# Two row numbers of a unit read from one cell, and the down product summed in 128 columns

## The chip, the cores and the metric

The kernel runs on one core of a Trainium2 chip. The metric is the device time of one execution in microseconds; the time before is the median of three runs, 480.02 us (478.76 to 480.81).

## What is computed

Eight graphs of 1,024 nodes with 128 features, all in float32. A graph convolution over the first 25 nodes of each graph is added to the normalized input, and then a mixture of experts works on all 8,192 tokens:

```python
x = x + gnn(layernorm(x), adj, ...)              # first 25 nodes only
xt = layernorm(x).reshape(8192, 128)
logits = xt @ Wr + br                            # 8 experts
top_p, top_idx = top_k(softmax(logits), 2)
weights = top_p / top_p.sum(-1)
xe = normalize(xt)[None] * ln_g[:, None] + ln_b[:, None]
h = gelu(einsum('end,edh->enh', xe, W1) + b1)    # 128 -> 512
y = einsum('enh,ehd->end', h, W2) + b2           # 512 -> 128
out = sum(weights * y[chosen])                   # the two chosen experts
x = x + out
```

The kernel computes only the two chosen experts of each token.

## The kernel before

Tokens are first normalized, routed, and written by POOL into a table in DRAM (`pool`), sorted by expert; a row holds a token's 128 features, each as a high and a low float16 part (`hi_part`, `lo_part`), and its number. When the counts are known, DVE makes a small table `unit_t`: for each unit of 256 rows (`UNIT`), in four rows of 128 words, the row of `pool` where it starts, and the offsets of its expert's weights and biases. There are 71 units (`NU`), eleven passes of six (`UNROLL`) and five more (`REST`). Every engine runs its own loop over the units (`unit_loop`), the first two passes as straight code, the rest as hardware loops, and the engines meet at semaphores:

- SyncE (`load`, L430): reads the unit's row into a register (L431), waits until the buffer is free (L438, six units back), and issues a transposing transfer of 256 rows (L439) to `bT`, one of six buffers. Then `load_ids` (L443) for the unit three before (`IDS_LAG`): it reads that unit's row anew (L446), waits for the store of the unit six before that one (L449), and issues the transfer of the token numbers to `kept` (L451). Units 4 to 11 also issue one padding transfer each (`pad`, L425 to L428), whose row number is a read of its own (L426). The first transfer waits in `head_sent` (L418) for POOL's writes. Both kinds of read are `value_load`, which checks the value against its bounds at run time.
- PE: `up` (L1287), 12 products of 256 columns, three for each of four parts of the 512 hidden values (high by high, high by low, low by high), into one of three `hidden` buffers in PSUM. Then `down` (L1300) of the unit two before. The stationary operand is a 128 x 128 piece of the split hidden values `hp`; the moving operand is `w2p`, in which a weight's high part and low part lie beside each other, 128 columns each. A `wide` product (L1314) takes the high part of `hp` by both, into 256 columns; a `narrow` one (L1319) takes the low part of `hp` by the high weights, added to the first 128 of those. Over four parts and two halves of the tokens that is 8 wide and 8 narrow products, each with a weight load of its own. Two PSUM banks (4 and 5) take turns.
- ACT (`gelus`, L675): four gelus (L680), then half of the float16 high part (L688).
- DVE: the other half of the high part (`first_parts`, L1070), the low part (`second_parts`, L1079), and for the unit three before two output steps: `output_first` (L1098) adds the scaled first 128 columns and the bias, `output_second` (L1105) adds the second 128 columns.
- POOL (`store`, L558): two scatters (L565) of 128 rows each into `picked`.

After the last unit the two rows of each token are fetched, weighted and added to the residual, and written out.

Of the kernel before, what the change touches and what calls it, by code (L numbers as in the profile page):

```python
# [19 lines left out]
ALU = mybir.AluOpType  # L20
# [4 lines left out]
I32 = mybir.dt.int32  # L25
# [3 lines left out]
P = 128  # L29
# [34 lines left out]
def build(nc, x, adj, gW1, gb1, gW2, gb2, fusion, Wr, br, ln_g, ln_b, W1, b1, W2, b2,  # L64
# [39 lines left out]
    with ExitStack() as ctx:  # L104
# [76 lines left out]
        of_unit = sb("of_unit", [P, 2])  # L181
        columns = sb("columns", [P, 4])
        unit_t = sb("unit_t", [1, 4, P], I32)
        unit_row, unit_w, unit_b, unit_d = (unit_t[:, i, 0:NU] for i in range(4))
        gx = sb("gx", [P, HALF, D])
        gsmall = sb("gsmall", [P, 64])
        gmean, gvar, grstd, gtmp = (gsmall[:, 2 * i:2 * i + 2] for i in range(4))
# [183 lines left out]
        def _(sp):  # L371
# [53 lines left out]
            def pad(e):  # L425
                row = sp.value_load(ct_i[0:1, e:e + 1], min_val=0, max_val=E * CAP)  # L426
                sp.dma_start(pool[bass.ds(row, UNIT), :].rearrange("(p a) w -> p (a w)", p=P), fill[:, :]  # L427
                             ).then_inc(padded, 16)  # L428

            def load(u, k, done):  # L430
                row = sp.value_load(unit_row[0:1, bass.ds(u, 1)], min_val=0, max_val=E * CAP)  # L431
                if isinstance(u, int) and u == 0:
                    head_sent()
                if isinstance(u, int) and 4 <= u < 4 + E:
                    pad(u - 4)
                if done(k, UNROLL) is not None:

                    sp.wait_ge(up_done[k], done(k, UNROLL))  # L438
                sp.dma_start_transpose(bT[:, k], pool[bass.ds(row, UNIT), 0:D].bitcast(F16)).then_inc(bT_in[k], 16)  # L439
                if done(k, IDS_LAG) is not None:  # L440
                    load_ids(u - IDS_LAG, k, IDS_LAG, done)

            def load_ids(u, k, lag, done):  # L443

                n = slot(k, lag)
                row = sp.value_load(unit_row[0:1, bass.ds(u, 1)], min_val=0, max_val=E * CAP)  # L446
                if done(k, lag + UNROLL) is not None:

                    sp.wait_ge(stored[n], done(k, lag + UNROLL, 16 * HALVES))  # L449
                with nc.allow_non_contiguous_dma(reason="one word of each row"):  # L450
                    sp.dma_start(kept[:, n, :].rearrange("p (a w) -> p a w", w=1),  # L451
                                 pool[bass.ds(row, UNIT), W_ID:W_ID + 1].bitcast(U32).rearrange("(a p) w -> p a w", p=P)
                                 ).then_inc(ids_in[n], 16)

            unit_loop(sp, load, mid=EARLY_PASSES, between=all_sent)
            for lag in range(IDS_LAG, 0, -1):
                load_ids(NU - lag, REST, lag, at_end)

            all_stored(sp)  # L460
# [246 lines left out]
        def _(ve):  # L707
# [41 lines left out]
            ve.memset(wmax[:, :], 0.0)  # L749
            ve.memset(onehot[:, :, B, :], 0.0)  # L750
            ve.wait_ge(ranks_consts, 5)
            ve.memset(e_step[:, :], 1.0)
            ve.memset(upto[:, 0:1], 0.0)
            ve.memset(before[:, 0:E], 0.0)
# [296 lines left out]
            after(ve.tensor_scalar(columns[:, 3:4], of_unit[:, 1:2], float(D), None, ALU.mult))  # L1051
            tell(ve.tensor_scalar(columns[:, 0:1], columns[:, 0:1], float(E * CAP), None, ALU.min), columns_ready)
            ve.wait_ge(columns_T, 1)
            tell(ve.tensor_copy(unit_t[0:1, :, :], bank[7][0:1, :].rearrange("p (i u) -> p i u", i=4)), table_ready)

            tell(ve.tensor_tensor(gate[:, 2, :], top[:, 1, :], top[:, 0, :], ALU.subtract), gates_in)
# [16 lines left out]
            def second_parts(k, lag, done):  # L1073

                n = slot(k, lag)

                ve.wait_ge(hi_done[n], done(k, lag))
                ve.wait_ge(halfway[n], done(k, lag, 2, 1))
                ve.scalar_tensor_tensor(hp[:, n % 3, 1, :], hidden[n % 3][:, :], scl[:, 1:2], hp[:, n % 3, 0, :],  # L1079
                                        ALU.mult, ALU.subtract).then_inc(split_done[n], 1)  # L1080

            def output(n):

                two = bank[4 + n % 2][:, :].rearrange("p (a w d) -> p a w d", a=HALVES, w=2)
                return two[:, :, 0, :], two[:, :, 1, :], ob[:, n, :, :]

            def output_first(u, k, lag, done):

                n = slot(k, lag)
                at = nc.values_load(unit_d[0:1, bass.ds(u - lag, 1)], engines=[mybir.EngineType.DVE], min_val=0,  # L1090
                                    max_val=(E - 1) * D, skip_runtime_bounds_check_because=TABLE_MIN)
                if done(k, lag + UNROLL) is not None:

                    ve.wait_ge(stored[n], done(k, lag + UNROLL, 16 * HALVES))
                ve.wait_ge(down_done[n], done(k, lag))
                first, _, to = output(n)
                bias = b2_all[:, bass.ds(at, D)].rearrange("p (a d) -> p a d", a=1).to_broadcast([P, HALVES, D])
                ve.scalar_tensor_tensor(to, first, scl[:, 4:5], bias, ALU.mult, ALU.add).then_inc(halfway[n], 1)  # L1098

            def output_second(k, lag, done):  # L1100

                n = slot(k, lag)
                ve.wait_ge(halfway[n], done(k, lag, 2))
                _, second, to = output(n)
                ve.scalar_tensor_tensor(to, second, scl[:, 4:5], to, ALU.mult, ALU.add).then_inc(evacuated[n], 1)  # L1105

            ve.wait_ge(b2_in, 16)

            def units(u, k, done):
                if done(k, 3) is not None:  # L1110
                    output_first(u, k, 3, done)
                if done(k, 1) is not None:
                    first_parts(k, 1, done)
                if done(k, 3) is not None:
                    output_second(k, 3, done)
                if done(k, 1) is not None:
                    second_parts(k, 1, done)

            unit_loop(ve, units)

            for lag in (3, 2, 1):
                output_first(NU, REST, lag, at_end)
                if lag == 3:
                    first_parts(REST, 1, at_end)
                output_second(REST, lag, at_end)
                if lag == 3:
                    second_parts(REST, 1, at_end)

# [17 lines left out]
        def _(pe):  # L1146
# [153 lines left out]
            def down(k, lag, done, w, then=None):  # L1300
# [6 lines left out]
                for c in range(HC):  # L1307
                    if c == 2 and then is not None:
                        held[then[0]] = where(then[1])
                    for a in range(HALVES):  # L1310
                        s = slice(c * UNIT + a * P, c * UNIT + (a + 1) * P)

                        def wide():
                            return pe.matmul(o[:, a * UNIT:(a + 1) * UNIT], hp[:, n % 3, 0, s],  # L1314
                                             w2p[:, bass.ds(w + 2 * c * P, 2 * P)], start=(c == 0 and a == 0),
                                             stop=(c == HC - 1 and a == HALVES - 1))

                        def narrow():
                            return pe.matmul(o[:, a * UNIT:a * UNIT + P], hp[:, n % 3, 1, s],  # L1319
                                             w2p[:, bass.ds(w + 2 * c * P, P)], start=False, stop=False)  # L1320

                        if c == 0:
                            wide()
                            narrow()
                        else:
                            narrow()
                            mm = wide()
                mm.then_inc(down_done[n], 1)

            held = {}  # L1330
# [37 lines left out]
```

## Time and profile before

| | before |
|---|---|
| median of 3 runs | 480.02 us |
| profiled execution | 479.14 us |
| its span, first to last instruction | 477.4 us |
| PE, DVE, ACT, POOL busy | 64%, 72%, 62%, 57% |
| granted TensorE clock, mean | 0.848 |

The profile is one execution. Busy shares are means over three stages with different limits: routing (to about 184 us), the units (from 184 to about 440 us), and the final sum. "PEld" is a weight load, "SPq" SyncE's own instructions (register loads, arithmetic, the issue of transfers), "issue" time in which an engine waited for nothing that the profile shows. A clock of 1.00 is 2.4 GHz, 0.50 is 1.2 GHz.

### The profile page before, as it was taken

Reading aid. Unit: us, or ns where it says so; the run is one execution under the profiler, and the core shown is the slowest. Engines: PE = TensorE matmul, PEld = TensorE weight load, DVE = VectorE, ACT = ScalarE, POOL = GpSimd, SP = SyncE. Lnnn points to the kernel's source line nnn. Section 1 sums busy time; section 2 is a strip of 40 time slices with the busy share of each in tenths; the row PEclk is TensorE's granted clock in tenths of the full one; section 3 lists DMA queues with packets and bytes.
Section 4 is the critical chain, followed back from the end, with each engine's and each line's share of the span. In section 5 each row is a group of like instructions: output and inputs, shape, how many; then the busy total and the mean of one; then the engine's idle time right before and its main releaser. Section 6 shows DMA issues by size and latency. Waiting matters only on the chain.

```text
span 477.4 us, 10115 instructions
## 1 busy us (share of the span) xinstructions
PE 307.7 (64%) x2442; PEld 249.1 (52%) x2443; DVE 343.6 (72%) x818; ACT 293.8 (62%) x607; POOL 272.8 (57%) x302
## 2 busy tenths in 40 slices
PE   1355259995790512867799888988888888891000
PEld 0344156974760401745688676766767667671000
DVE  6666687260685981756869888889888888892895
ACT  2477457279104711954868877877878787780763
POOL 2034777777777777675447656556555565665000
PEclk9999999666755555988989999999999999997555
DMA  6896111111111114454333333333333333331999
GB/s 173 238 304 202 52 56 48 54 50 56 48 53 58 46 50 128 92 106 100 80 73 93 78 83 73 82 88 72 83 80 76 67 77 64 68 72 23 353 372 318
DMA packets 101953, 51.16 MB, mean 107 GB/s; under 512 B 64332, under 2 KB 96538, under 8 KB 101926
## 3 DMA queue, kind: packets, MB, share of 16 engines
q1 hardware_dynamic: 93286, 33.99, 28.8%
q0 software_dynamic: 8640, 16.87, 11.2%
q8 instruction: 10, 0.16, 0.1%
q14 instruction: 17, 0.14, 0.1%
HBM read 19.18 MB, written 23.14 MB: 89 GB/s over the span
## 4 chain that ended last, share of the span: by engine, by line
SPq 42%; POOL 24%; issue 17%; DVE 7%; DMA 6%; PE 1%; ACT 1%; POOLq 0%; DVEq 0%; ACTq 0%
POOL pool L515 23%; SPq L439 19%; SPq L431 7%; SPq L446 7%; SPq L451 7%; DMA shared<-picked 2%; DVE res L1138 2%; DMA pool<-rows,pos 2%; DVE res L1143 1%; DVE stats L854 1%; DMA res<-in_x_dram 1%; SPq L426 1%; SPq L427 1%; PE bank L1202 1%; DMA shared<-pool 1%
## 5 line engine op out<-in xcount | busy, mean ns | idle before, releaser
L565 POOL DMA_INDIRECT picked<-shared,kept x142 | 139.7, 984 | 94.2 <-DVE shared L1105 50.8
L680 ACT ACTIVATE hidden<-hidden,b1T,scl 128x256 f32<-128x256 f32 x284 | 135.3, 537 | 57.2 <-PE hidden L1296 56.9
L515 POOL DMA_INDIRECT pool<-rows,pos x128 | 128.9, 1007 | 64.3 <-issue 37.2
L1296 PE MATMUL hidden<-shared,w1p 128*128 128x256 f16 x852 | 113.0, 281 | 43.2 <-DMA shared<-pool 38.8
L1296 PEld LDWEIGHTS hidden<-shared,w1p 128*128 x852 | 77.8, 100 | 73.3 <-issue 62.6
L1314 PE MATMUL bank<-w2p,shared 128*128 x568 | 107.8, 276 | 2.4 <-DVE shared L1079 2.4
L1319 PE MATMUL bank<-w2p,shared 128*128 x568 | 91.9, 222 | 0.0
L1079 DVE SCALAR_TENSOR_TENSOR shared<-hidden,scl,shared 128x1024 f16<-128x1024 f32 x71 | 90.6, 1275 | 0.3
L1070 DVE TENSOR_SCALAR shared<-hidden,scl 128x512 f16<-128x512 f32 x71 | 53.2, 750 | 18.6 <-ACT hidden L680 12.0
L1314 PEld LDWEIGHTS bank<-w2p,shared 128*128 128x128 f16 x568 | 56.4, 99 | 9.3 <-issue 3.0
L1202 PE MATMUL bank<-ident,xt 128*128 128x128 f32 x64 | 22.8, 460 | 57.8 <-ACT xt L607 57.8
L1098 DVE SCALAR_TENSOR_TENSOR shared<-bank,scl,xtT 128x256 f32<-128x256 f32 x71 | 34.2, 482 | 35.4 <-PE bank L1314 33.3
L1319 PEld LDWEIGHTS bank<-w2p,shared 128*128 128x128 f16 x568 | 56.4, 99 | 2.1
L688 ACT ACTIVATE shared<-hidden,scl 128x512 f16<-128x512 f32 x71 | 48.8, 687 | 6.7
L1202 PEld LDWEIGHTS bank<-ident,xt 128*128 128x128 f32 x64 | 12.0, 193 | 67.3 <-issue 60.2
L703 ACT ACTIVATE shared<-shared,gate 128x128 f32<-128x128 f32 x64 | 20.4, 390 | 22.4 <-DMA shared<-picked 22.3
L1105 DVE SCALAR_TENSOR_TENSOR shared<-bank,scl,shared 128x256 f32<-128x256 f32 x71 | 33.7, 475 | 0.1
L1211 PE MATMUL hidden<-wr_sb,xtT 128*128 128x8 f32 x128 | 29.6, 362 | 2.2 <-ACT xtT L616 2.0
L1211 PEld LDWEIGHTS hidden<-wr_sb,xtT 128*128 128x128 f32 x128 | 28.4, 328 | 3.4 <-ACT xtT L616 2.3
L908 DVE TENSOR_TENSOR base<-hidden,base 128x8 f32<-128x8 f32 x8 | 1.3, 166 | 37.6 <-PE hidden L1222 37.5
L602 ACT ACTIVATE norm<-norm 128x16 f32<-128x16 f32 x8 | 1.7, 216 | 39.4 <-DVE norm L866 39.4
L607 ACT ACTIVATE xt<-res,norm 128x128 f32<-128x128 f32 x60 | 23.9, 480 | 1.9 <-DVE norm L874 1.9
(191 smaller groups left out, 326.2 us busy)
## 6 DMA issues: line engine op xcount, KB each, us to landing
shared<-picked SPq DMA_DIRECT2D x16, 512.0 KB, 6.5
res<-in_x_dram SPq DMA_DIRECT2D x8, 512.0 KB, 5.8
out_dram<-res SPq DMA_DIRECT2D x16, 256.0 KB, 6.0
picked<-shared,kept POOLq DMA_INDIRECT x142
w1f<-in_L_ffn_W_dram SPq DMA_DIRECT2D x1, 2048.0 KB, 11.6
w2f<-in_L_ffn_W_dram SPq DMA_DIRECT2D x4, 512.0 KB, 10.8
pool<-rows,pos POOLq DMA_INDIRECT x128, 2.3
shared<-in_L_gnn_W_dram SPq DMA_DIRECT2D x2, 640.0 KB
```

Source lines behind the costliest of these rows:

```text
L439: sp.dma_start_transpose(bT[:, k], pool[bass.ds(row, UNIT), 0:D].bitcast(F16)).then_inc(bT_in[k], 16)
L515: po.indirect_dma_start(pool, bass.IndirectOffsetOnAxis(ap=pos[:, g, b, which:which + 1], axis=0), rows[:, g, b, :], None).then_inc(landed ...
L565: po.indirect_dma_start(picked, bass.IndirectOffsetOnAxis(ap=kept[:, n, a:a + 1], axis=0), ob[:, n, a, :], None, bounds_check=2 * N - 1, o ...
L680: ins = act.activation(hidden[k % 3][:, c * UNIT:(c + 1) * UNIT], hidden[k % 3][:, c * UNIT:(c + 1) * UNIT], ACT.Gelu, bias=b1T[:, bass.ds ...
L688: act.activation(hp[:, k % 3, 0, 0:HSPLIT], hidden[k % 3][:, 0:HSPLIT], ACT.Copy, scale=scl[:, 1:2]).then_inc(hi_done[k], 1)
L1070: ve.tensor_scalar(hp[:, n % 3, 0, HSPLIT:], hidden[n % 3][:, HSPLIT:], scl[:, 1:2], None, ALU.mult).then_inc(halfway[n], 1)
L1079: ve.scalar_tensor_tensor(hp[:, n % 3, 1, :], hidden[n % 3][:, :], scl[:, 1:2], hp[:, n % 3, 0, :], ALU.mult, ALU.subtract).then_inc(split ...
L1202: mm = pe.transpose(bank[4 + h][:, (b % 4) * P:(b % 4 + 1) * P], xt[:, g % 2, b, :], ident[:, :])
L1211: mm = pe.matmul(bank[6][:, b * E:(b + 1) * E], xtT[:, b * P:(b + 1) * P], wr_sb[:, :], start=True, stop=True)
L1296: mm = pe.matmul(o, w1p[:, bass.ds(w + (2 * c + wa) * P, P)], bT[:, k, xa, :], start=(m == 0), stop=(m == 2))
L1314: return pe.matmul(o[:, a * UNIT:(a + 1) * UNIT], hp[:, n % 3, 0, s], w2p[:, bass.ds(w + 2 * c * P, 2 * P)], start=(c == 0 and a == 0), st ...
L1319: return pe.matmul(o[:, a * UNIT:a * UNIT + P], hp[:, n % 3, 1, s], w2p[:, bass.ds(w + 2 * c * P, P)], start=False, stop=False)
```

## The change

A new table `unit_rows` has a cell of four words for each unit: the first holds the unit's own row, the second the row of the unit three before. DVE zeroes it at the start and fills it with two copies from the PSUM row that also becomes `unit_t`. SyncE reads the first two words of a cell with one call, `both_rows`, and gives a reason for leaving the bounds check out; `load_ids` gets the second value instead of reading anew. The last three units' numbers are read from cells behind the last unit.

In `down`, the three products of each piece go into the same 128 columns: low by high weights, high by high weights, high by low weights, 24 products of 128 columns. DVE's two output steps become one, with the scale and the bias, and `halfway` is told once a unit instead of twice.

```diff
-        unit_row, unit_w, unit_b, unit_d = (unit_t[:, i, 0:NU] for i in range(4))
+        unit_w, unit_b, unit_d = (unit_t[:, i, 0:NU] for i in range(1, 4))
+        unit_rows = sb("unit_rows", [1, P, 4], I32)
...
+            def both_rows(u):
+
+                _, pair = nc.values_load_multi_w_load_instructions(
+                    unit_rows[0:1, bass.ds(u, 1), 0:2].rearrange("o u r -> o (u r)"), engines=[mybir.EngineType.SP], min_val=0,
+                    max_val=E * CAP, skip_runtime_bounds_check_because=TABLE_MIN)
+                return pair
+
             def load(u, k, done):
-                row = sp.value_load(unit_row[0:1, bass.ds(u, 1)], min_val=0, max_val=E * CAP)
+                row, row_back = both_rows(u)
...
                 if done(k, IDS_LAG) is not None:
-                    load_ids(u - IDS_LAG, k, IDS_LAG, done)
-
-            def load_ids(u, k, lag, done):
+                    load_ids(row_back, k, IDS_LAG, done)
+
+            def load_ids(row, k, lag, done):
 
                 n = slot(k, lag)
-                row = sp.value_load(unit_row[0:1, bass.ds(u, 1)], min_val=0, max_val=E * CAP)
...
             for lag in range(IDS_LAG, 0, -1):
-                load_ids(NU - lag, REST, lag, at_end)
+                load_ids(both_rows(NU + IDS_LAG - lag)[1], REST, lag, at_end)
...
+            ve.memset(unit_rows[0:1, :, :], 0)
...
             ve.wait_ge(columns_T, 1)
+            ve.tensor_copy(unit_rows[0:1, 0:NU, 0], bank[7][0:1, 0:NU])
+            ve.tensor_copy(unit_rows[0:1, IDS_LAG:NU + IDS_LAG, 1], bank[7][0:1, 0:NU])
             tell(ve.tensor_copy(unit_t[0:1, :, :], bank[7][0:1, :].rearrange("p (i u) -> p i u", i=4)), table_ready)
...
-                ve.wait_ge(halfway[n], done(k, lag, 2, 1))
+                ve.wait_ge(halfway[n], done(k, lag))
...
-                first, _, to = output(n)
                 bias = b2_all[:, bass.ds(at, D)].rearrange("p (a d) -> p a d", a=1).to_broadcast([P, HALVES, D])
-                ve.scalar_tensor_tensor(to, first, scl[:, 4:5], bias, ALU.mult, ALU.add).then_inc(halfway[n], 1)
-
-            def output_second(k, lag, done):
-
-                n = slot(k, lag)
-                ve.wait_ge(halfway[n], done(k, lag, 2))
-                _, second, to = output(n)
-                ve.scalar_tensor_tensor(to, second, scl[:, 4:5], to, ALU.mult, ALU.add).then_inc(evacuated[n], 1)
+                sums = bank[4 + n % 2][:, 0:UNIT].rearrange("p (a d) -> p a d", a=HALVES)
+                ve.scalar_tensor_tensor(ob[:, n, :, :], sums, scl[:, 4:5], bias, ALU.mult, ALU.add).then_inc(evacuated[n], 1)
...
-                        def wide():
-                            return pe.matmul(o[:, a * UNIT:(a + 1) * UNIT], hp[:, n % 3, 0, s],
-                                             w2p[:, bass.ds(w + 2 * c * P, 2 * P)], start=(c == 0 and a == 0),
-                                             stop=(c == HC - 1 and a == HALVES - 1))
-
-                        def narrow():
-                            return pe.matmul(o[:, a * UNIT:a * UNIT + P], hp[:, n % 3, 1, s],
-                                             w2p[:, bass.ds(w + 2 * c * P, P)], start=False, stop=False)
-
-                        if c == 0:
-                            wide()
-                            narrow()
-                        else:
-                            narrow()
-                            mm = wide()
+                        to = o[:, a * P:(a + 1) * P]
+                        pe.matmul(to, hp[:, n % 3, 1, s], w2p[:, bass.ds(w + 2 * c * P, P)],
+                                  start=(c == 0 and a == 0), stop=False)
+                        for part in range(2):
+                            mm = pe.matmul(to, hp[:, n % 3, 0, s], w2p[:, bass.ds(w + (2 * c + part) * P, P)], start=False,
+                                           stop=(part == 1 and c == HC - 1 and a == HALVES - 1))
```

## Rows read from the trace of the kernel before

**Rows 1.** The chain that ended last: shares of the span by engine, by line.

```profile
SPq 42%; POOL 24%; issue 17%; DVE 7%; DMA 6%; PE 1%; ACT 1%; POOLq 0%; DVEq 0%; ACTq 0%
POOL pool L515 23%; SPq L439 19%; SPq L431 7%; SPq L446 7%; SPq L451 7%; DMA shared<-picked 2%; DVE res L1138 2%; DMA pool<-rows,pos 2%; DVE res L1143 1%; DVE stats L854 1%; DMA res<-in_x_dram 1%; SPq L426 1%; SPq L427 1%; PE bank L1202 1%; DMA shared<-pool 1%
```

**Rows 2.** Stretch: us, busy PE, PEld, DVE, ACT, POOL (instructions), PEclk, DMA, GB/s.

```profile
230.30:422.30 192.00, 166.47 (x1628) 136.22 (x1627) 162.11 (x233) 150.45 (x291) 114.47 (x117) 0.99 0.35 77
```

**Rows 3.** Chain in order of time, 319 to 326 us: start us, us, what.

```profile
321.13 0.29 SPq L446
...
321.71 0.04 SPq L449
...
322.76 0.16 SPq L431
...
323.04 0.05 SPq L439
```

**Rows 4.** Instructions of line L446: ns min/median/max, first and last start.

```profile
L446 SPq FUSED_REGOPS  x98: 46/152/160, 193.1 to 427.4; - x98
L446 SPq TENSOR_LOAD <-unit_t x71: 269/279/452, 192.6 to 427.1; - x71
L446 SPq SEQ_ASSERT  x71: 18/18/23, 193.3 to 427.6; - x71
```

**Rows 5.** Timeline of SyncE: start us, us, line, operation (loads 12 and 70).

```profile
230.98 1.25 SPq L439 DMA_TRANSPOSE shared<-pool  x1
...
422.32 1.21 SPq L439 DMA_TRANSPOSE shared<-pool  x1
```

**Rows 6.** Timeline of the weight loads, one unit, 196.5 to 199.3 us.

```profile
196.54 1.30 PEld L1296 LDWEIGHTS hidden<-shared,w1p 128*128 x12
197.85 0.10 PEld L1314 LDWEIGHTS bank<-w2p,shared 128*128 128x128 f16 x1
...
198.46 0.10 PEld L1314 LDWEIGHTS bank<-w2p,shared 128*128 128x128 f16 x1
198.51 0.10 PEld L1319 LDWEIGHTS bank<-w2p,shared 128*128 128x128 f16 x1
198.62 0.10 PEld L1314 LDWEIGHTS bank<-w2p,shared 128*128 128x128 f16 x1
...
199.12 0.10 PEld L1314 LDWEIGHTS bank<-w2p,shared 128*128 128x128 f16 x1
```

**Rows 7.** Weight loads at 126.5 us, routing stage; that stretch's busy times, clock.

```profile
126.49 0.29 PEld L1222 LDWEIGHTS hidden<-onehot,ones 128*128 128x128 bf16 x8
126.40:126.90 0.50, 0.47 (x12) 0.36 (x10) 0.00 (x0) 0.00 (x0) 0.49 (x2) 1.00 0.01 0
```

**Rows 8.** Timeline of ACT, gelus of the units 2 and 3.

```profile
196.06 1.90 ACT L680 ACTIVATE hidden<-hidden,b1T,scl 128x256 f32<-128x256 f32 x4
...
198.57 1.90 ACT L680 ACTIVATE hidden<-hidden,b1T,scl 128x256 f32<-128x256 f32 x4
```

**Rows 9.** Timeline of DVE, first output steps of two units.

```profile
200.24 0.48 DVE L1098 SCALAR_TENSOR_TENSOR shared<-bank,scl,xtT 128x256 f32<-128x256 f32 x1
...
202.87 0.48 DVE L1098 SCALAR_TENSOR_TENSOR shared<-bank,scl,xtT 128x256 f32<-128x256 f32 x1
```

**Rows 10.** Timeline of POOL, first and last of six scatters in a row.

```profile
323.17 0.98 POOL L565 DMA_INDIRECT picked<-shared,kept  x1 [1.92 <-issue]
...
329.61 0.98 POOL L565 DMA_INDIRECT picked<-shared,kept  x1 [0.30 <-issue]
```

**Rows 11.** Timeline of DVE, idle time in brackets; chain, 184 to 185 us.

```profile
4.97 1.65 DVE L854 BATCH_NORM_STATS2 stats<-res 128x6 f32<-128x128 f32 x8 [2.13 <-DMA res<-in_x_dram]
179.33 0.68 DVE L1054 CAST unit_t<-hidden 1x512 int32<-1x512 f32 x1 [1.17 <-PE hidden L1276]
184.45 0.03 SPq L418
```

**Rows 12.** Chain in order of time, 430 to 433 us.

```profile
431.57 0.50 DVE shared L1105
```

More of the change, by code:

```diff
@@ L1077, in second_parts, with output @@
                 ve.wait_ge(hi_done[n], done(k, lag))
-                ve.wait_ge(halfway[n], done(k, lag, 2, 1))
+                ve.wait_ge(halfway[n], done(k, lag))
                 ve.scalar_tensor_tensor(hp[:, n % 3, 1, :], hidden[n % 3][:, :], scl[:, 1:2], hp[:, n % 3, 0, :],
                                         ALU.mult, ALU.subtract).then_inc(split_done[n], 1)
[L1082 to L1087, printed above, removed]
+            def output(u, k, lag, done):
                 n = slot(k, lag)
@@ L1110, in units @@
                 if done(k, 3) is not None:
-                    output_first(u, k, 3, done)
+                    output(u, k, 3, done)
                 if done(k, 1) is not None:
                     first_parts(k, 1, done)
-                if done(k, 3) is not None:
-                    output_second(k, 3, done)
                 if done(k, 1) is not None:
@@ L1121, in _ @@
             for lag in (3, 2, 1):
-                output_first(NU, REST, lag, at_end)
+                output(NU, REST, lag, at_end)
                 if lag == 3:
                     first_parts(REST, 1, at_end)
-                output_second(REST, lag, at_end)
                 if lag == 3:
```

## The prediction

> **What bounds the kernel now.** I read the chain of work that ended last first. It gives SyncE's queue 42% of the span, and the four lines behind it, L439, L431, L446 and L451, are one loop, the fetch of a unit's tokens [rows 1]. The table by stage shows where: the stretch from 230.30 to 422.30 us takes 192 of 477.4 us, and no compute engine fills it: PE is busy 166.5 us, DVE 162.1, ACT 150.5, POOL 114.5, at a granted clock of 0.99, the 2.4 GHz level [rows 2]. The chain in order of time shows why: in every unit the steps of SyncE follow each other with nothing but short pauses between ("issue", 17% of the whole chain, [rows 1]). A part of one unit stands in [rows 3]; the wait for an old store (L449) ends there at once. So this stage is not a transfer that is late but an instruction stream that is full: load 12 is issued at 230.98, load 70, the last, at 422.32, thus 191.34 / 58 = 3.30 us a unit [rows 5]. Anything taken off SyncE comes off the period until the next engine is full.
>
> **What comes off SyncE.** Each unit reads two row numbers, at L431 and L446, and each read is three instructions: the register load (279 ns median), register arithmetic (152) and an assertion (18) [rows 4]. The change reads both numbers with one load, and gives a reason to skip the bounds check. I count stretches, so that the pauses are in:
> - the whole read of L446 goes: from 321.13, where its load starts, to 321.71, where the wait of L449 starts: 0.58 us [rows 3];
> - at L431 the load stays and the check goes: from 322.76 to 323.04, where L439 begins: 0.28 us [rows 3].
>
> Sum 0.86 us, so SyncE would need 3.30 - 0.86 = 2.44 us a unit. Two things are not in the trace. The load now brings two words: between nothing and a second load with its pause, 0.28 + 0.03 = 0.31 us [rows 4]. And the 152 ns of arithmetic might hold more than the check (an address, or the wait for the loaded word): between nothing and 0.15 + 0.04 = 0.19 us, once instead of twice [rows 4]. I take nothing for both: one instruction is asked for, and its nearest row is today's load; and the arithmetic stands beside an assertion, which is what a check needs. A price below nothing is excluded, since no remaining instruction gets smaller. With both ends SyncE needs 2.44 to 2.94 us.
>
> **What is late next.** Below 3.30 us the period is set by the engine that needs most for a unit. The first units, fetched ahead of need, show each engine running without a pause:
> - PE: the up product begins its weight loads at 196.54 and the down product at 197.85, 1.31 us; the last of the down's 16 loads is at 199.12, and another can start 0.05 us behind the load of a wide product, as at 198.46 and 198.51: 199.17 - 197.85 = 1.32 us. Together 2.63 us [rows 6].
> - ACT: from gelus to gelus 198.57 - 196.06 = 2.51 us [rows 8].
> - DVE, with both output steps: 202.87 - 200.24 = 2.63 us [rows 9]. The change removes one of them (0.50 us, [rows 12]), so 2.63 - 0.50 = 2.13 stays; DVE drops out of the race.
> - POOL: six scatters start from 323.17 to 329.61, 1.29 us each, two a unit: 2.58 us [rows 10].
>
> **The down product.** Eight wide products of 256 columns and eight narrow ones of 128 become 24 of 128: the same 3,072 columns, but 24 weight loads instead of 16. A 128-column product takes 0.05 us (198.46 to 198.51) and a 256-column one 0.11 [rows 6], so 24 x 0.055 = 1.32 us, as before, if weight loads keep up with one per 0.055 us. The nearest row says so: eight products of at most 64 columns with eight weight loads of 128 x 128, 16 bits, took 0.29 us in all; less the last load's own 0.10, (0.29 - 0.10) / 7 = 0.027 us a load, at a granted clock of 1.00 [rows 7]. Those eight also add into overlapping columns without a visible stall. So PE stays at 2.63 and becomes the bound; POOL is 0.05 behind.
>
> **Hidden costs.** DVE writes the new table with two copies ahead of the cast that took 0.68 us for 512 words; each has 71 words, so they cost between a little and 0.68 each, at most 1.4 us. SyncE passes its wait for the scattered tokens (L418) only at 184.45, 4.4 us after the cast ended at 180.01 [rows 11]; that hides them, and without that cover they would cost those 1.4 us once. The memset of the table lies in DVE's 2.13 us of idle time ahead of 4.97 [rows 11]. SyncE's waits are the old ones; with SyncE ahead, the one for the store nine units back can now hold up the next unit's fetch, which is then already several units early. In the tail the removed output step takes 0.5 us off the last chain [rows 12].
>
> **The sum.** Loads 1 to 3 save the check alone, 3 x 0.28 = 0.84 us. Loads 4 to 12, which carry the padding transfers and stay SyncE-bound, save 9 x 0.86 = 7.7. For the 58 units after them I take 2.70 us, PE's 2.63 plus 0.07 for the loop's turn every sixth unit and the hand-overs among engines that are all within 0.12 us of each other: 58 x (3.30 - 2.70) = 34.8 us. With the tail's 0.5: 0.84 + 7.7 + 34.8 + 0.5 = 43.9 us. The profiled execution took 479.14 us (span 477.4 and 1.7 around it), 0.9 below the median of the runs, 480.02; 43.9 off the median gives 436 us.
>
> **Rivals.**
> - *SyncE stays the bound.* The load is done once per word, or the arithmetic stays. At 2.75 us a unit: 58 x 0.55 + 9 x 0.55 + 0.8 + 0.5 = 38.2, so 442 us; with both, 2.94: 58 x 0.36 + 9 x 0.36 + 0.3 + 0.5 = 24.9, so 455 us. For it: no row shows a load of two words. Against: the edit asks for one.
> - *The weight loads set PE's pace.* Today's down has a load every (198.62 - 198.46) / 2 = 0.08 us on average [rows 6]. If the loads and not the columns set that, 24 take 1.92 us, the unit 3.23, and 58 x 0.07 + 8.6 + 0.5 = 13.2 leaves 467 us. Against it: loads 0.05 apart in the same rows, and 0.027 in [rows 7]. The Trainium skill (TensorE: Matmul & The Clock Gate, section Back-to-back issue gap) speaks for it: a sustained stream of weight load and 128-column product settles at about 81 ns a product, so 1.94 us for 24, an estimate. The trace agrees with its 56 ns for the bare product, and has a faster stream than its 81 in [rows 7].
> - *Slower: the weight loads don't overlap at all* when three 128-column products follow each other. Each load is busy 0.10 us [rows 6]; 24 take 2.4, PE needs 3.71 us a unit, 58 x 0.41 = 23.8 us lost against 9.1 won: 495 us. It decides from the point where 1.31 + 24 x exceeds 3.30 + 9.1 / 58, that is x = 0.089 us a product. Against: consecutive loads 0.05 apart overlap in [rows 6].
> - *Tighter coupling.* With POOL, ACT and PE near 2.6, each late hand-over hits another: 2.9 us a unit, 480.0 - 9.1 - 58 x 0.40 = 448 us. Or SyncE's gain is given back in full, and the time stays at 480.
>
> **How the numbers follow.** Forecast (2.58 to 2.80 us a unit) 0.74; SyncE still the bound 0.12; coupling 0.05; weight loads at 0.08 us 0.03; slower 0.04; all given back 0.02. The low end is POOL's 2.58, should PE fall below it: 58 x 0.72 + 9.1 = 50.9, so 429; I give 428. The high end is SyncE with both bounds, 455. A measurement of this kernel can tell about 0.5%, 2.4 us, from no change. Faster by more than that: 0.74 + 0.12 + 0.05 + 0.03 = 0.94; same 0.02; slower 0.04.
>
> **What would show it.** Right: no L446 load and no assertion on SyncE, transposes 2.6 to 2.8 us apart, SyncE waiting on L438 or L449, PE's share of the steady stage above 0.9, PE no longer waiting for the fetch, one DVE output of 0.48 us, 24 loads in about 1.35 us. Wrong: two register loads a unit, transposes issued back to back at 2.75 us or more, a down of 1.9 us or more, or a new wait between the engines that holds the unit above 2.85.

## The result, and the profile after

The changed kernel takes 449.01 us (median; 448.06 to 449.90), the kernel before, beside it on the same chip, 480.41. The ratio is 0.935, 95% interval 0.931 to 0.939: 31.4 us less, where 43.9 were forecast. The time lies inside the forecast's range (428 to 455), 13 us above its point.

The page of the changed kernel, chain that ended last, by engine and by line:

```profile
PE 35%; POOL 26%; SPq 12%; issue 11%; DMA 7%; DVE 6%; ACT 1%; POOLq 0%; ACTq 0%; DVEq 0%
POOL pool L522 25%; PE hidden L1291 17%; PE bank L1312 11%; PE bank L1309 6%; SPq L447 5%; DMA shared<-picked 3%; SPq L433 2%; SPq L458 2%; DMA pool<-rows,pos 2%; DVE res L1133 1%; DMA shared<-pool 1%; DVE res L1138 1%; DVE stats L862 1%; D
```

SyncE's queue fell from 42% [rows 1] to 12%; the two products of PE took its place. The table by stretch says the same (columns as in [rows 2]):

```profile
222.00:392.00 170.00, 164.65 (x2126) 146.32 (x2125) 144.44 (x177) 151.70 (x295) 115.07 (x118) 1.00 0.42 90
```

PE is busy 164.65 of 170 us, 97%, against 87% before [rows 2], at the same clock. SyncE's read is one line now, with no assertion and no arithmetic of 152 ns [rows 4]:

```profile
L433 SPq TENSOR_LOAD <-unit_rows x74: 473/486/683, 181.4 to 392.2; - x74
L433 SPq FUSED_REGOPS  x45: 60/60/66, 227.6 to 368.9; - x45
```

But the load of two words takes 486 ns (median), not the 279 of one. Loads 12 and 70 on SyncE's timeline, which answer to [rows 5]:

```profile
224.86 1.96 SPq L447 DMA_TRANSPOSE shared<-pool  x1
...
385.06 1.19 SPq L447 DMA_TRANSPOSE shared<-pool  x1
```

That is 160.20 / 58 = 2.76 us a unit, after 3.30. Since SyncE now runs ahead of PE, the period is better read where PE's results come out, at the first gelu of unit 12 and of unit 70: the kernel before (first fence), the changed kernel (second).

```profile
235.84 0.54 ACT L680 ACTIVATE hidden<-hidden,b1T,scl 128x256 f32<-128x256 f32 x1 [0.46 <-PE hidden L1296]
...
426.81 0.54 ACT L680 ACTIVATE hidden<-hidden,b1T,scl 128x256 f32<-128x256 f32 x1 [0.41 <-PE hidden L1296]
```

```profile
232.61 0.54 ACT L687 ACTIVATE hidden<-hidden,b1T,scl 128x256 f32<-128x256 f32 x1 [0.66 <-PE hidden L1291]
...
397.67 0.54 ACT L687 ACTIVATE hidden<-hidden,b1T,scl 128x256 f32<-128x256 f32 x1
```

The period is 165.06 / 58 = 2.846 us, against 190.97 / 58 = 3.293. Of the 29.3 us between the two spans (477.4 and 448.1), 3.2 are won before unit 12, 25.9 between units 12 and 70, and about 0.1 behind.

Within that mean the units are not alike. One pass of six on ACT's timeline:

```profile
296.13 1.90 ACT L687 ACTIVATE hidden<-hidden,b1T,scl 128x256 f32<-128x256 f32 x4
...
298.78 1.90 ACT L687 ACTIVATE hidden<-hidden,b1T,scl 128x256 f32<-128x256 f32 x4
...
301.88 1.90 ACT L687 ACTIVATE hidden<-hidden,b1T,scl 128x256 f32<-128x256 f32 x4 [0.41 <-PE hidden L1291]
...
304.96 1.90 ACT L687 ACTIVATE hidden<-hidden,b1T,scl 128x256 f32<-128x256 f32 x4 [0.39 <-PE hidden L1291]
...
307.80 1.90 ACT L687 ACTIVATE hidden<-hidden,b1T,scl 128x256 f32<-128x256 f32 x4 [0.15 <-PE hidden L1291]
...
310.45 1.90 ACT L687 ACTIVATE hidden<-hidden,b1T,scl 128x256 f32<-128x256 f32 x4
...
313.10 1.90 ACT L687 ACTIVATE hidden<-hidden,b1T,scl 128x256 f32<-128x256 f32 x4
```

Three intervals are 2.65 us; the others are 3.10, 3.08 and 2.84, and there ACT waits for PE's up product. The six make 16.97 us. The same pattern returns in nearly every pass of the steady stage: the three late gelus are those of units 0, 1 and 2 of a pass. PE's weight loads show what PE does then: first a slow unit, then a clean one.

```profile
300.92 0.55 PEld L1291 LDWEIGHTS hidden<-shared,w1p 128*128 x6 [0.42 <-issue]
301.48 0.10 PEld L1309 LDWEIGHTS bank<-w2p,shared 128*128 128x128 f16 x1
...
302.09 0.15 PEld L1312 LDWEIGHTS bank<-w2p,shared 128*128 128x128 f16 x2
302.39 0.10 PEld L1309 LDWEIGHTS bank<-w2p,shared 128*128 128x128 f16 x1
...
303.04 0.59 PEld L1291 LDWEIGHTS hidden<-shared,w1p 128*128 x6
304.00 0.55 PEld L1291 LDWEIGHTS hidden<-shared,w1p 128*128 x6 [0.37 <-issue]
...
306.14 1.25 PEld L1291 LDWEIGHTS hidden<-shared,w1p 128*128 x12
307.40 0.10 PEld L1309 LDWEIGHTS bank<-w2p,shared 128*128 128x128 f16 x1
...
308.68 0.15 PEld L1312 LDWEIGHTS bank<-w2p,shared 128*128 128x128 f16 x2
308.79 1.25 PEld L1291 LDWEIGHTS hidden<-shared,w1p 128*128 x12
```

In the clean unit the up's twelve loads stand in one row, and up and down take 308.79 - 306.14 = 2.65 us. In the slow unit the up is cut in half by an idle time that ends in "issue", so that PE waited for nothing but its own queue, and the down has a pause from 302.09 + 0.15 to 302.39. Both pauses stand where line L1279, PE's lookup of a unit's weight offset, is in the program. So the changed kernel is held by a second instruction stream that is full: PE's.

What that queue holds can be counted. PE's address instructions for the down product (PEldq is its queue), before and after:

```profile
L1314 PEldq ALU_OP  x49: 32/32/42, 195.2 to 431.2; - x49
L1314 PEldq FUSED_REGOPS  x22: 42/42/42, 210.4 to 417.3; - x22
...
L1319 PEldq ALU_OP  x147: 32/32/32, 195.4 to 431.5; - x147
L1319 PEldq FUSED_REGOPS  x66: 46/46/46, 210.5 to 418.2; - x66
```

```profile
L1309 PEldq ALU_OP  x196: 32/32/42, 195.6 to 402.5; - x196
L1309 PEldq FUSED_REGOPS  x88: 42/46/46, 208.9 to 390.1; - x88
...
L1312 PEldq ALU_OP  x196: 32/32/32, 195.7 to 402.6; - x196
L1312 PEldq FUSED_REGOPS  x88: 46/46/46, 209.0 to 390.2; - x88
...
L1279 PEldq TENSOR_LOAD <-unit_t x93: 297/303/490, 181.0 to 394.6; - x93
```

Before, 284 addresses, four for each of 71 down products; after, 568, eight each, because the high and the low weights are two operands now. In the slow units consecutive addresses start 0.124 us apart, and a register load with its own address takes 0.46 us (at 300.36 its address begins, at 300.82 the next instruction). While the products of units 0 and 1 of a pass run, PE reads two offsets each (that of the unit two before, anew, in the up product, and the next unit's in the down product); unit 0's own is read ahead of its up, at the loop's turn, and the other units have one or none. The first two units' queue therefore needs (8 up + 8 down) x 0.124 + 2 x 0.46 = 2.9 us; their ups start 3.10 apart (306.14 - 303.04), and of the 0.2 that is left a wait takes 0.1 (302.84 to 302.95). With four addresses for the down it would need 2.6, an estimate, and hide behind 2.65 us of products. That was the theory for the experiments.

### The profile page after: what moved, and what is told of

It is laid out like the page before. It is cut to its first block, busy times and chain, and to the rows that moved or that the text cites. A ratio compares the mean times of both kernels' runs of the same rounds, so it can differ in the third digit from the quotient of the medians.

```text
span 448.1 us, 11079 instructions
## 1 busy us (share of the span) xinstructions
PE 302.6 (68%) x3010; PEld 258.9 (58%) x3011; DVE 320.4 (72%) x750; ACT 292.8 (65%) x607; POOL 273.8 (61%) x302
## 4 chain that ended last, share of the span: by engine, by line
PE 35%; POOL 26%; SPq 12%; issue 11%; DMA 7%; DVE 6%; ACT 1%; POOLq 0%; ACTq 0%; DVEq 0%
POOL pool L522 25%; PE hidden L1291 17%; PE bank L1312 11%; PE bank L1309 6%; SPq L447 5%; DMA shared<-picked 3%; SPq L433 2%; SPq L458 2%; DMA pool<-rows,pos 2%; DVE res L1133 1%; DMA shared<-pool 1%; DVE res L1138 1%; DVE stats L862 1%; DMA res<-in_x_dram 1%; SPq L427 1%
## 5 line engine op out<-in xcount | busy, mean ns | idle before, releaser
L1291 PE MATMUL hidden<-shared,w1p 128*128 128x256 f16 x852 | 110.9, 277 | 18.9 <-DMA shared<-pool 15.9
L1312 PE MATMUL bank<-w2p,shared 128*128 x1136 | 106.8, 220 | 0.0
L1309 PE MATMUL bank<-w2p,shared 128*128 x568 | 101.7, 221 | 2.2 <-DVE shared L1089 2.1
L1291 PEld LDWEIGHTS hidden<-shared,w1p 128*128 x852 | 78.7, 99 | 37.0 <-issue 27.0
L1312 PEld LDWEIGHTS bank<-w2p,shared 128*128 128x128 f16 x1136 | 88.6, 99 | 1.2
L1309 PEld LDWEIGHTS bank<-w2p,shared 128*128 128x128 f16 x568 | 56.0, 99 | 7.0 <-issue 5.4
L1133 DVE SCALAR_TENSOR_TENSOR res<-shared,gate,res 128x128 f32<-128x128 f32 x64 | 18.2, 346 | 9.8 <-DMA shared<-picked 9.7
```

What stands on the lines that cost most here:

```text
L1291: mm = pe.matmul(o, w1p[:, bass.ds(w + (2 * c + wa) * P, P)], bT[:, k, xa, :], start=(m == 0), stop=(m == 2))
L1309: pe.matmul(to, hp[:, n % 3, 1, s], w2p[:, bass.ds(w + 2 * c * P, P)], start=(c == 0 and a == 0), stop=False)
L1312: mm = pe.matmul(to, hp[:, n % 3, 0, s], w2p[:, bass.ds(w + (2 * c + part) * P, P)], start=False, stop=(part == 1 and c == HC - 1 and a == ...
```

## The experiments

All times are medians, all ratios against the kernel before on the same chip; the periods are from gelu 12 to gelu 70 of one profiled execution each.

| kernel | us | ratio, 95% interval | period, us |
|---|---|---|---|
| changed kernel | 449.01 | 0.935 (0.931 to 0.939) | 2.846 |
| SyncE's part alone | 443.08 | 0.922 (0.918 to 0.927) | 2.765 |
| down and output alone | 482.16 | 1.002 (0.999 to 1.005) | 3.310 |
| changed, PE without lookup | 442.24 | 0.922 (0.917 to 0.928) | 2.727 |
| changed, no re-reads on PE | 441.95 | 0.920 (0.916 to 0.925) | 2.724 |
| changed, four addresses a down | 441.65 | 0.920 (0.916 to 0.924) | 2.723 |
| changed, offsets kept | 441.82 | 0.918 (0.916 to 0.921) | 2.716 |
| same, two loads on SyncE | 451.13 | 0.939 (0.937 to 0.940) | 2.845 |
| changed, rows kept on SyncE | 447.08 | 0.932 (0.928 to 0.936) | 2.831 |
| changed, offsets and rows kept | 439.50 | 0.916 (0.913 to 0.919) | 2.687 |
| SyncE's part, offsets kept | 444.06 | 0.925 (0.923 to 0.927) | 2.666 |
| the same again | 442.80 | 0.922 (0.918 to 0.925) | 2.752 |
| SyncE's part, offsets and rows kept | 436.07 | 0.909 (0.905 to 0.912) | 2.634 |

**Each part alone.** First the kernel before with SyncE's part (the table, one load, no check):

```diff
-                row = sp.value_load(unit_row[0:1, bass.ds(u, 1)], min_val=0, max_val=E * CAP)
+                row, row_back = both_rows(u)
```

> The kernel before with SyncE's part of the change alone: one table, one register load of two words a unit, no bounds check; the down product keeps its 16 wide and narrow products and DVE its two output steps. Theory (SyncE's full stream was the bound, the rest of the change only keeps PE from growing): most of the gain is here, 446 to 454 us, the units about 2.8 to 2.9 us apart, limited at the start of each pass of six by PE's register loads. Rival (the down's and DVE's part carries a share of its own, since DVE with two output steps needs 2.63 us a unit): 456 to 465 us.

It is 5.9 us faster than the whole change (443.08 against 449.01; the intervals of the ratios don't meet). SyncE's part carries the whole gain, and the rest takes some of it back, which neither theory had expected.

Then the rest alone, with SyncE as before:

```diff
-                row, row_back = both_rows(u)
+                row = sp.value_load(unit_row[0:1, bass.ds(u, 1)], min_val=0, max_val=E * CAP)
```

> The changed down product and the single output step alone; SyncE reads its two row numbers by two checked reads, as before. Theory: SyncE's 3.30 us a unit stays, 478 to 481 us, no difference that can be told. Rival (the down's part gains by itself, for instance in the first units and in the last chain, where an output step of 0.50 us goes): 470 to 476 us.

482.16 us, 1 us above the theory's range, but at a ratio of 1.002 whose interval holds 1: at 3.31 us a unit SyncE covers both the output step saved and the addresses added. The theory holds.

**What holds PE.** Four ways to shorten PE's queue. No lookup at all:

```diff
-                return nc.values_load(unit_w[0:1, bass.ds(u, 1)], engines=[mybir.EngineType.PE], min_val=0,
-                                      max_val=(E - 1) * 2 * H, skip_runtime_bounds_check_because=TABLE_MIN)
+                return 0
```

> The changed kernel, but PE never looks up the offset of a unit's weights: all units use the first expert's, so PE's stream has no register load and no address from a register. Theory (the 0.20 us a unit by which the mean period of 2.85 us stands above PE's clean 2.65 are bubbles of PE's own sequencer at the start of a pass of six units, where it has two register loads in one unit): the period falls to 2.62 to 2.70 us, 449 - 58 x 0.15 to 0.22 gives 436 to 441 us. Rival (the bubbles are late fetches or the hand-overs between engines, SyncE's need being near 2.65 too): 445 to 450 us.

442.24 us at 2.727: the bubbles (PE's idle times in the slow units) go and the rival falls, but the time lies above the theory's 441, and the period above its 2.70. There SyncE is next: the chain is 41% SyncE again, and its loads 12 and 70 start at 227.46 and 383.69, 2.69 us apart.

Only the two re-reads dropped:

```diff
-                    up(u, k, done, held[0], None if done(k, 2) is None else (-2, u - 2))
+                    up(u, k, done, held[0])
+                    held[-2] = held[0]
...
+                        held[-1] = held[1]
```

> The changed kernel, but the two offsets that PE reads anew in the first two units of each pass (those of the two units whose down product is still to come) are not read: the new units' own offsets are taken in their place, which is the wrong expert where the expert changes. Six register loads a pass instead of eight, at most one in any unit but the first, which has two. Theory (two register loads in one unit's stream of products are what PE's sequencer can't hide): the two periods of 3.10 us fall to about 2.70, the pass from 17.0 to 16.2 us, 58 x 0.13 = 7.5 us less, 439 to 443 us. Rival (the turn of the loop itself, with its branch and its waits against registers, makes the bubbles): 446 to 450 us.

441.95 us, as the theory said: two register loads in six units are worth 7 us.

The same with the right offsets, kept in registers over the loop's turn:

```diff
+                if k == UNROLL - 1:
+                    for i, n in enumerate((UNROLL - 2, UNROLL - 1, 0)):
+                        pe.reg_mov(keep[i][mybir.EngineType.PE], held[n])
```

> The changed kernel, with PE's offsets of the last two units, and of the next pass's first, kept in three registers over the turn of the loop: one register load a unit, each in the middle of a down product, as in the units that already run at 2.65 us. The result is the kernel's. Theory (two loads in one unit make the bubbles): as without the re-reads, a mean period near 2.72 us, now paced by SyncE; 440 to 443 us. Rival (the three register moves and the kept addresses cost PE's sequencer as much as the loads did): 445 to 450 us.

441.82 us, as expected. The pass on ACT's timeline is now 16.08 us (296.47 to 312.55), with one long interval, 2.82, at the loop's turn:

```profile
296.47 1.91 ACT L687 ACTIVATE hidden<-hidden,b1T,scl 128x256 f32<-128x256 f32 x4
...
299.29 1.91 ACT L687 ACTIVATE hidden<-hidden,b1T,scl 128x256 f32<-128x256 f32 x4
...
301.95 1.91 ACT L687 ACTIVATE hidden<-hidden,b1T,scl 128x256 f32<-128x256 f32 x4
...
312.55 0.54 ACT L687 ACTIVATE hidden<-hidden,b1T,scl 128x256 f32<-128x256 f32 x1
```

And the other side of the sum: the loads stay, four addresses go, while the 24 products and 24 weight loads stay.

```diff
-                            mm = pe.matmul(to, hp[:, n % 3, 0, s], w2p[:, bass.ds(w + (2 * c + part) * P, P)], start=False,
+                            mm = pe.matmul(to, hp[:, n % 3, 0, s], w2p[:, bass.ds(w + 2 * c * P, P)], start=False,
```

> The changed kernel, but the third product of each piece takes the high weights again, where the low ones belong: 24 products and 24 weight loads a unit as before, but four addresses computed for the down product instead of eight. The low part of the weights is left out of the result. Theory (each address is an instruction of PE's queue, 0.11 to 0.12 us apart, and with eight of them and two register loads the queue falls behind the products at the start of a pass): the mean period falls from 2.85 to 2.74 to 2.79 us, as with the old down, which also has four: 442 to 446 us. Rival (it is the 24 weight loads and products themselves that the queue is late with): 448 to 451 us.

441.65 us at 2.723, at the lower edge of the theory's 442 to 446 us and below its 2.74. This kernel's down has 284 addresses, all at L1309; L1312 has none:

```profile
L1309 PEldq ALU_OP  x196: 32/32/42, 194.3 to 393.7; - x196
L1309 PEldq FUSED_REGOPS  x88: 42/46/51, 207.4 to 381.1; - x88
```

So it is neither the number of products nor of weight loads that PE's queue was late with, but addresses and register loads together; taking away either kind brings the mean to 2.72. With four addresses the cure is not whole: the gelus of units 1 and 2 of a pass are back at 2.65 us or little more, but that of unit 0, which has the loop's turn and its own lookup ahead of it, still comes 3.1 to 3.3 behind the one before.

**What SyncE's words cost.** In the changed kernel, the rows of the last three units kept in registers, so that SyncE reads one word a unit:

```diff
-                row, row_back = both_rows(u)
+                rows[k] = row = nc.values_load(unit_row[0:1, bass.ds(u, 1)], engines=[SPE], min_val=0,
+                                               max_val=E * CAP, skip_runtime_bounds_check_because=TABLE_MIN)
+                if k >= UNROLL - IDS_LAG:
+                    sp.reg_mov(keep_row[k - UNROLL + IDS_LAG], row)
```

> The changed kernel with only SyncE's rows kept in registers (one load of one word a unit, 0.28 us in place of 0.48); PE reads its offsets as in the changed kernel, eight loads a pass. Theory (in the changed kernel PE's sequencer paces the units, so the 0.20 us of the second word are covered there, but for the first loads, 9 x 0.2 = 1.8 us): 446 to 449 us. Rival (SyncE shares in the pace of the changed kernel): 436 to 441 us.

447.08 us, inside the theory's range; the period stays (2.831). With PE's queue full, SyncE's second word is covered in the steady units. Ahead of them it is not: from load 0 to load 12 this kernel needs 37.08 us, the changed kernel 39.10.

The next two start from the kernel with kept offsets, where PE covers SyncE little. Two loads of one word each:

```diff
-                _, pair = nc.values_load_multi_w_load_instructions(
-                    unit_rows[0:1, bass.ds(u, 1), 0:2].rearrange("o u r -> o (u r)"), engines=[mybir.EngineType.SP], min_val=0,
-                    max_val=E * CAP, skip_runtime_bounds_check_because=TABLE_MIN)
-                return pair
+                return [nc.values_load(
+                    unit_rows[0:1, bass.ds(u, 1), i:i + 1].rearrange("o u r -> o (u r)"), engines=[mybir.EngineType.SP], min_val=0,
+                    max_val=E * CAP, skip_runtime_bounds_check_because=TABLE_MIN) for i in range(2)]
```

> The kernel with the kept offsets, where SyncE reads the two row numbers by two loads of one word each, both without the bounds check. Theory (SyncE paces the kernel with the kept offsets, and a load of two words, 0.48 us, is cheaper than two of one, 0.28 each with a pause of 0.03, by 0.10 to 0.13 us): 67 units from the fourth on at 0.10 to 0.13 more, 6.7 to 8.7 us more than with one load: 447 to 451 us. Rival (SyncE has room there): 441 to 444 us.

451.13 us, just above the theory's upper end: its loads 12 and 70 start at 226.80 and 393.38, 2.872 us a unit, against (382.74 - 225.93) / 58 = 2.704 with one load of two words. The difference, 0.17 us, is above the 0.10 to 0.13 expected; two loads also bring more pauses and address arithmetic.

And one load of one word, the rows kept as above:

> The changed kernel, with PE's offsets and SyncE's rows of the last three units kept in registers: SyncE has one load of one word a unit, and the second table is gone. Theory (the second word costs SyncE 0.20 us a unit, and SyncE paces the kernel with the kept offsets at 2.72 us): PE's 2.65 us is next, 58 x 0.05 to 0.07 = 3 to 4 us and 9 x 0.2 = 1.8 in the first loads less: 436 to 439 us. Rival (POOL's 2.58 us and PE's 2.65 hold each other up, or SyncE was not the pace): 441 to 444 us.

439.50 us: 2.3 less than with two words, though the intervals of the ratios overlap, and above the theory's 436 to 439, because PE's mean is 2.687 and not 2.65: the loop's turn (2.81 in place of 2.65) remains. One pass on ACT's timeline:

```profile
295.35 1.91 ACT L689 ACTIVATE hidden<-hidden,b1T,scl 128x256 f32<-128x256 f32 x4
...
311.43 1.91 ACT L689 ACTIVATE hidden<-hidden,b1T,scl 128x256 f32<-128x256 f32 x4
```

That is 16.08 us, as with two words. So the second word was not what paced the steady passes; in the profiled executions the gain lies ahead of them, with the first gelu of unit 12 at 230.38 us against 232.63, and in the two passes after it. The loads, with two loads (one word each), with one load of two words, with one of one word:

```profile
L433 SPq TENSOR_LOAD <-unit_rows x142: 262/276/485, 182.1 to 398.3; - x142
```

```profile
L433 SPq TENSOR_LOAD <-unit_rows x74: 476/483/697, 180.9 to 386.7; - x74
```

```profile
L438 SPq TENSOR_LOAD <-unit_t x71: 265/282/482, 181.0 to 373.7; - x71
```

A second word in the same load costs 0.20 us, about three quarters of a load of its own.

**The old down with free queues.** SyncE's part with the old products and both output steps, and PE's offsets kept as above:

> SyncE's part alone, with the old down product of 16 wide and narrow products and DVE's two output steps, and PE's offsets kept in registers. Theory (the bubbles at the start of a pass are PE's register loads with either down, smaller with 16 products, and SyncE at about 2.7 us a unit is next): 58 x 0.03 to 0.06 less than the 443.1 us without kept registers, 440 to 442 us, no difference from the new down with kept offsets. Rival (24 products cost PE's queue more than 16 by themselves): 3 us or more below the new down with kept offsets.

444.06 us fits neither: the units ran at 2.67 us, as hoped, yet the time was no better. It was measured again.

> The old down product with PE's offsets in registers and SyncE's one load of two words, measured a second time with more rounds: in the first measurement its units ran at 2.67 us where the new down with the same registers ran at 2.72, and yet its time was 2 us longer (444.1 against 441.8). Theory (the 2 us are the spread of the first units, in which loads land irregularly): 440 to 442.5 us. Rival (they come with this kernel, ahead of the steady units or behind them): 443 to 445 us again.

442.80 us (440.22 to 444.88), between the two, and this time the profiled execution ran at 2.752. The two executions of the same program differ by 0.086 us a unit, and SyncE's load took 484 ns (median) in one and 506 in the other. Why it does, and whether this kernel differs at all from the new down with kept offsets (441.82), stays open.

Last, both kinds of registers kept, with the old down:

> The old down product of 16 wide and narrow products, with PE's offsets and SyncE's rows both kept in registers: SyncE reads one word a unit. Beside the same kernel with the new down (439.5 us) it tells what the new down is worth when no queue is short of time. Theory (the new down saves nothing on the period, since POOL's 2.58 us and PE's 2.63 to 2.65 bound either form, and DVE's second output step is worth about 0.5 us in the last chain): 438 to 441 us, no difference that can be told. Rival (the new down is worth its removed output step in every unit, since DVE with both steps needs 2.63 us): 443 us or more.

436.07 us, below the theory's 438 to 441 and faster than both kernels of this case. It also lies below the new down with the same registers, 439.50, and the intervals of the ratios don't meet (0.905 to 0.912 against 0.913 to 0.919). The periods, 2.634 and 2.687, give 58 x 0.053 = 3.1 us of these 3.4. The rival is refuted, as the output step that the new down removes is worth nothing in the units (behind the first gelu of unit 70 the old down takes 51.96 us and the new one 50.90), and the theory's "no difference" falls too: the new down costs 3 us here. PE's up products show where, from the last of a pass to the second of the next, across the loop's turn, with the old down (first fence) and the new (second):

```profile
287.43 1.30 PEld L1305 LDWEIGHTS hidden<-shared,w1p 128*128 x12
...
292.70 1.30 PEld L1305 LDWEIGHTS hidden<-shared,w1p 128*128 x12
```

```profile
290.88 1.25 PEld L1290 LDWEIGHTS hidden<-shared,w1p 128*128 x12
...
296.36 1.25 PEld L1290 LDWEIGHTS hidden<-shared,w1p 128*128 x12
```

These two units take 5.27 us with the old down, twice its 2.63, and 5.48 with the new, 0.18 above twice its 2.65. With 0.02 for each of six units that is the 0.30 by which a pass is longer: 311.43 - 295.35 = 16.08 us against 307.74 - 291.96 = 15.78, by ACT's gelus. The 24 products are not what costs the turn: without any lookup they run through it at 2.65 us a unit (nine units from 286.12 to 309.97). PE's queue, with its eight addresses a down, is the likely cause again, but at the turn it was not tried by itself. The busy times of the kernel at 436 us, columns as in [rows 2]:

```profile
250.00:380.00 130.00, 130.00 (x1386) 118.44 (x1384) 130.00 (x198) 124.32 (x248) 96.04 (x98) 1.00 0.43 95
```

PE and DVE are both busy in all of the 130 us, and POOL leads the chain with 44%: three engines need nearly the same time for a unit, as [rows 6], [rows 9] and [rows 10] had it (2.63, 2.63 and 2.58 us).

## Why the prediction was right, and where it wasn't

**SyncE bounds, and gives way: right.** The change's SyncE part alone is faster, the rest alone changes nothing, and SyncE's chain share falls from 42% to 12%.

**The price of SyncE's read: one of two terms missed.** The check went with its arithmetic, taken at nothing, rightly: no FUSED_REGOPS of 152 ns is left. The second word, taken at nothing too, costs 0.20 us, inside its bounds of 0 to 0.31. The value at that end was the wrong choice. In the steady units of the whole change it hardly shows, since PE covers it (2.831 without it, 2.846 with it). With PE's queue relieved, SyncE's 2.7 us and PE's pass are nearly level: the chain is SyncE's with 41% where PE has no lookup, and PE's with 34% (SyncE 12%) where it keeps its offsets.

**PE at 2.63 next: right for the products, wrong for the queue.** The clean unit takes 2.65 us, up and down, and 24 weight loads keep up. The first is at 307.40 and the next up at 308.79, 1.39 us or 0.058 each. The rival of 0.08 us a product is out, and so is the slower one, whose point was 0.089. The Trainium skill (TensorE: Matmul & The Clock Gate, section Back-to-back issue gap) gives about 81 ns for a sustained stream of weight loads and 128-column products; these rows show 58 ns for load and product, and the measured figure decides here.

**2.70 = 2.63 + 0.07: the step that failed.** The allowance for "the loop's turn and the hand-overs" measured 2.846 - 2.65 = 0.20 us, and hand-overs among engines were not the cause: PE's own instruction stream was. In a steady pass three gelus are late by 0.45, 0.43 and 0.19, 1.07 / 6 = 0.18 a unit; longer passes just behind unit 12 make up the rest. Of that the turn is about 0.03, since 16.08 / 6 - 2.65 is what stays in the kernel with kept offsets; the 2.84 us are not the turn but the pause in the down product of the second slow unit. The sum for the down product had counted columns and weight loads. It had not counted the four more addresses that splitting the wide product needs in each unit. The prediction had shown that SyncE's stream was full of register work; the same question, asked of PE, would have found 12 addresses and two loads in the first units of a pass, 12 x 0.124 + 0.92 + 0.2 = 2.6 us, already at PE's 2.63.

That the time lies in the range is in part luck. The period of 2.846 us is above the forecast's 2.58 to 2.80, and just under the 2.85 that it named as a sign of being wrong. The range reached to 455 for a dearer read on SyncE, and that room took in a loss on PE's queue, for which no term stood.

**The sum.** Units 12 to 70 were to give 34.8 us and gave 25.9; the period explains 58 x (2.846 - 2.70) = 8.5 of the 8.9. Ahead of unit 12, 8.5 were forecast and 3.2 won. By loads: the first went out 1.2 us later (185.76 against 184.61 in the trace before; in SyncE's part alone, with the same two copies of the table, it went out at 183.20, so the copies are not the cause); from load 0 to load 12 it took 39.10 us against 46.37, so 7.3 instead of 8.5, while the second word alone would account for 9 x 0.20 = 1.8 (with one word the stretch is 2.0 shorter); and from load 12 to its gelu 7.75 us against 4.86, 2.9 lost. This last differs from kernel to kernel (5.1 us with SyncE's part alone, 6.1 with both kinds of registers kept and the old down), in passes where transfers land irregularly; its cause was not tried. In the tail about 0.1 us showed of the 0.5.

**The rivals.** The time, 449, is nearly that of "tighter coupling" at 2.9 us a unit (448, chance 0.05), but that named late hand-overs, and the runs show a queue. "SyncE stays the bound" had a price near the measured one (2.75 us against 2.7) but not its place: SyncE comes up to the bound only once PE's queue is shortened.

## What to carry to other kernels

When an engine is bound by its instruction stream, count the streams of the others too before the change: addresses from registers and register loads, unit by unit, over a whole turn of the loop, and not only means or busy times. A split of one wide instruction into two costs queue slots even where the engine's work stays the same; here the whole change is 5.9 us slower than the part of it that relieves SyncE, and taking four addresses a unit off PE's queue is worth 7 us. Measure the parts of a change apart, since the smaller kernel may be the faster one.

## What the runs showed of the hardware, unexpected

- A register load of two neighbouring words takes 483 to 511 ns (median) on SyncE and one of a single word 272 to 282: the second costs 0.20 us or more, not nothing.
- On PE's queue, an address worked out from a register costs about 0.124 us between starts although the trace gives it 46 ns, and a register load with its address 0.46 though the trace gives the load 0.30; weight loads and products behind them wait, and the profile calls it "issue".
- The same program ran its units at 2.67 us in one execution and at 2.75 in another, with SyncE's two-word load at 484 and 506 ns.
